# The direction layer and the attention layers in one block, and low parts of two tiles per layer on VectorE

### What does this kernel compute?

```python
# _L1: direction layer, residual = hid
for j in range(2):
    mask = (adj == j + 1).astype(hid.dtype)
    weight = mask / (jnp.sum(mask, axis=-1, keepdims=True) + 1e-13)
    direct_list.append(jnp.einsum('bnm,bmd->bnd', weight, hid))
out = relu(concatenate(direct_list) @ W + b) + residual
out = layer_norm(out, gamma, beta)
# _L2: attention
Q, K, V = x @ Wq, x @ Wk, x @ Wv
w = softmax(where(adj == 0, -inf, Q K^T * scale))
x = layer_norm(x + (w @ V) @ Wo + bo, gamma, beta)
# _L3: two layers k
q, kk = x Wq[k]^T + bq[k], x Wk[k]^T + bk[k]
attn = where(adj == 0, 0, softmax(where(adj == 0, -1e10, q kk^T / scale)))
x = layer_norm(x + (attn @ x) Wc[k]^T, ln_g[k], ln_b[k])
```

### Which lines change?

The five engine programs of the direction layer become functions, which the block of the attention layers calls first; the block and the cleanup between the two are gone. The PSUM buffers of the attention layers are laid out in another order, so that the first layer's first two pieces go to `ps_t`, and waits on the direction layer's semaphores stand where buffers or rows are taken over. The fixed `order[0]` lists the same six pieces in the same order as before. For tiles 6 and 7 of each attention layer, the second half of the low part of the probabilities (two pieces of 256 columns) is written by VectorE instead of GpSimd. In the attention layers' `high` and `low` the bank is also taken from `bank(l, i)`.

```diff
@@ attention_layers @@
-def attention_layers(nc, consts, x_in, x_other, out, stored, mask, xT, qT, v, weights, N):
+def attention_layers(nc, consts, direction, x_in, x_other, out, stored, mask, xT, qT, v, weights, N):
...
-    order[0] = [f for f in order[0] if f not in PROJECTED_BEFORE and f not in [("X", i) for i in range(TURNED_BEFORE // 2)]]
+    order[0] = [("V", 1), ("X", 3), ("V", 2), ("Q", 1, 0), ("Q", 1, 1), ("V", 3)]
...
+    def by_pool(g):
+
+        return g % T < T - 2
+
+    def parts_of(g):
+
+        return 2 * sum(by_pool(i) == by_pool(g) for i in range(g + 1))
...
-        ps_s = [pb(f"ps_s{j}", [P, N]) for j in range(2)]
+        ps_p = pb("ps_p", [P, HALF])
+        ps_o = pb("ps_o", [P, HALF])
+        ps_s = [pb("ps_s0", [P, N])]
         ps_t = pb("ps_t", [P, N])
-        ps_o = pb("ps_o", [P, HALF])
-        ps_p = pb("ps_p", [P, HALF])
+        ps_s.append(pb("ps_s1", [P, N]))
         ring = [ps_p[:], ps_t[:, 0:HALF], ps_t[:, HALF:2 * HALF]]
 
+        def bank(l, i):
+
+            return ring[(base[l] + i + (l == 0)) % RING]
...
         @block.sync
         def _(sp):
+            direction.sync(sp)
+
+            sp.wait_ge(direction.new_done, T)
             for w in weights[1:]:
                 w.sync(sp)
...
+            direction.gpsimd(pool)
             for l, w in enumerate(weights):
...
                 for g in range(l * T, (l + 1) * T):
-                    if g + 1 < (l + 1) * T:
+                    if by_pool(g + 1) and g + 1 < (l + 1) * T:
                         p_low(g + 1)
...
+            direction.scalar(act)
             for l in range(L):
...
-                ps = ring[n % RING]
+                ps = bank(l, i)
                 if n >= RING:
 
                     pe.wait_ge(proj_lo, n - RING + 1)
+                elif n == RING - 1:
+
+                    pe.wait_ge(direction.proj_lo, direction.tiles)
...
+                    else:
+                        pe.wait_ge(direction.new_done, T)
                     for c in range(DC):
...
                     elif k == T // 2 or k == 3 * T // 4:
-                        pe.wait_ge(prob_low_2, 2 * g + 4 * k // T - 1)
+                        pe.wait_ge(prob_low_2 if by_pool(g) else prob_low_3, parts_of(g) - 2 + 4 * k // T - 1)
...
+            direction.tensor(pe)
+
+            pe.wait_ge(direction.out_read, T - 1)
             for l in range(L):
...
         @block.vector
         def _(dve):
+            direction.vector(dve)
             dve.memset(v_hi[:, :, D:D + 1].bitcast(F32), 1.0).then_inc(ones_made, 1)
...
+                if not by_pool(g):
+                    dve.wait_ge(prob_high, 2 * g + 2)
+                    for k in (2, 3):
+                        part = slice(k * T // 4, (k + 1) * T // 4)
+                        dve.tensor_tensor(prob_lo[g % 2][:, part, :], prob[g % 2][:, part, :],
+                                          prob_hi[g % 2][:, part, :].bitcast(F32), ALU.subtract).then_inc(prob_low_3, 1)
@@ direction_layer @@
+class Direction:
+
+
+    def __init__(self, sync, gpsimd, scalar, tensor, vector, out_full, out_read, proj_lo, new_done, tiles):
+        self.sync, self.gpsimd, self.scalar, self.tensor, self.vector = sync, gpsimd, scalar, tensor, vector
+        self.out_full, self.out_read, self.proj_lo, self.new_done, self.tiles = out_full, out_read, proj_lo, new_done, tiles
...
-    with nc.cleanup_on_exit(), ExitStack() as ctx:
+    with ExitStack() as ctx:
...
-        block = ctx.enter_context(nc.Block())
...
-        @block.sync
-        def _(sp):
+        def sync(sp):
...
-        @block.gpsimd
-        def _(pool):
+        def gpsimd(pool):
...
-        @block.scalar
-        def _(act):
+        def scalar(act):
...
-        @block.tensor
-        def _(pe):
+        def tensor(pe):
...
-        @block.vector
-        def _(dve):
+        def vector(dve):
...
+        return Direction(sync, gpsimd, scalar, tensor, vector, out_full, out_read, proj_lo, new_done, NP + NEXT + len(PROJECTED_BEFORE))
@@ graph_net @@
-        direction_layer(nc, "dir", consts, xT, qT, v, fold, x_a, x_b, adj, preload.mask, adj_turned, w_dir_parts, b_dir, gamma1, beta1, N)
+        direction = direction_layer(nc, "dir", consts, xT, qT, v, fold, x_a, x_b, adj, preload.mask, adj_turned, w_dir_parts, b_dir, gamma1, beta1, N)
...
-        attention_layers(nc, consts, x_b, x_a, out, out_stored, preload.mask, xT, qT, v, [fold] + last, N)
+        attention_layers(nc, consts, direction, x_b, x_a, out, out_stored, preload.mask, xT, qT, v, [fold] + last, N)
```

More of the change, by code:

```diff
@@ L233, in attention_layers @@
         ln_c = [sb(f"ln_c{j}", [P, 4]) for j in range(2)]
-        ps_s = [pb(f"ps_s{j}", [P, N]) for j in range(2)]
+        ps_p = pb("ps_p", [P, HALF])
+        ps_o = pb("ps_o", [P, HALF])
+        ps_s = [pb("ps_s0", [P, N])]
         ps_t = pb("ps_t", [P, N])
-        ps_o = pb("ps_o", [P, HALF])
-        ps_p = pb("ps_p", [P, HALF])
+        ps_s.append(pb("ps_s1", [P, N]))
         ring = [ps_p[:], ps_t[:, 0:HALF], ps_t[:, HALF:2 * HALF]]
+        def bank(l, i):
+            return ring[(base[l] + i + (l == 0)) % RING]
         names = ("proj_full proj_hi proj_lo ones_made score_full bias_used shifted turned exp_done prob_high prob_low_1 "
-                 "prob_low_2 out_full out_read has_key_made inv_made stats_part stats_done rstd_part rstd_done normed new_part "
+                 "prob_low_2 prob_low_3 out_full out_read has_key_made inv_made stats_part stats_done rstd_part rstd_done normed new_part "
                  "new_done res_biased last_part last_done")
         (proj_full, proj_hi, proj_lo, ones_made, score_full, bias_used, shifted, turned, exp_done, prob_high, prob_low_1,
-         prob_low_2, out_full, out_read, has_key_made, inv_made, stats_part, stats_done, rstd_part, rstd_done, normed, new_part,
+         prob_low_2, prob_low_3, out_full, out_read, has_key_made, inv_made, stats_part, stats_done, rstd_part, rstd_done, normed, new_part,
          new_done, res_biased, last_part, last_done) = (sem(n) for n in names.split())
```

### What did one profiled run look like?

The page is one execution under the profiler, slowest core; times in us unless marked ns, Lnnn a source line. Parts: engine busy times, 40 slices in busy tenths (PEclk is TensorE's granted clock), DMA queues, the critical chain, the costliest instruction groups (busy, mean ns, idle before and its releaser), DMA issues. The chain is left out here.

```text
span 478.1 us, 9790 instructions; the slowest of 8 cores (473.5 to 478.1 us)
## 1 busy us (share of the span) xinstructions
PE 439.2 (92%) x3792; PEld 387.6 (81%) x3792; DVE 358.9 (75%) x742; ACT 274.2 (57%) x472; POOL 164.1 (34%) x271
## 2 busy tenths in 40 slices
PE   6897999999999999999889997999989999899993
PEld 5785778788787877889768986899978898889983
DVE  5768999999989967776646876667856878667873
ACT  2328899888988887435154663434444555335461
POOL 2120531011021102120001765246770388704885
PEclk9899999999999999999999999999999999999999
DMA  7499410110129022500062302200000000000010
GB/s 223 108 224 194 113 44 3 46 47 2 45 95 265 8 35 89 175 1 2 13 239 90 100 35 79 56 0 1 0 1 2 0 2 1 0 1 3 22 34 34
DMA packets 18830, 29.08 MB, mean 61 GB/s; under 512 B 3544, under 2 KB 13152, under 8 KB 18784
## 3 DMA queue, kind: packets, MB, share of 16 engines
q1 hardware_dynamic: 18768, 28.46, 20.9%
q10 hardware_dynamic: 16, 0.00, 0.0%
HBM read 21.11 MB, written 1.05 MB: 46 GB/s over the span
## 5 line engine op out<-in xcount | busy, mean ns | idle before, releaser
L1625 DVE CUSTOM_DVE_ANT_0 heads_score<-heads_ps_s,bias_bias 128x1024 f32<-128x1024 f32 x64 | 77.8, 1217 | 9.7 <-PE heads_ps_s L1510 9.7
L1446 ACT ACTIVATE heads_prob<-heads_score,heads_row_min 128x1024 f32<-128x1024 f32 x64 | 73.5, 1148 | 19.4 <-DVE heads_row_min L1625 18.1
L1536 PEld LDWEIGHTS heads_ps_t<-ident,heads_prob 128*128 128x128 f32 x512 | 57.9, 140 | 23.0 <-ACT heads_prob L1446 10.7
L1536 PE MATMUL heads_ps_t<-ident,heads_prob 128*128 128x128 f32 x512 | 68.3, 275 | 7.5 <-DVE heads_attT_lo L1645 2.5
L371 PE MATMUL att_ps_o<-v_hi,att_prob_hi 128*128 128x258 f32 x192 | 56.4, 294 | 3.9 <-DVE att_y L549 2.2
L341 ACT ACTIVATE att_prob<-att_ps_t 128x512 f32<-128x512 f32 x48 | 26.1, 596 | 55.9 <-PE att_ps_t L443 55.9
L958 POOL TENSOR_TENSOR bias_bias<-bias_bias,bias_edges 128x1024 f32<-128x1024 f32 x8 | 19.1, 2391 | 111.2 <-DVE bias_bias L944 111.2
L272 POOL TENSOR_TENSOR att_prob_lo<-att_prob,att_prob_hi 128x256 fp32r<-128x256 f32 x48 | 34.8, 747 | 57.4 <-ACT att_prob_hi L346 57.4
L372 PE MATMUL att_ps_o<-v_lo,att_prob_hi 128*128 128x258 f32 x192 | 54.2, 282 | 0.0
L373 PE MATMUL att_ps_o<-v_hi,att_prob_lo 128*128 128x258 f32 x192 | 54.1, 282 | 0.0
L1510 PE MATMUL heads_ps_s<-k_stack,q_stack 96*128 96x512 f32 x128 | 44.9, 433 | 2.5 <-DVE mask L1098 1.6
(11 more groups left out here) (333 smaller groups left out, 1135.2 us busy)
## 6 DMA issues: line engine op xcount, KB each, us to landing
bias_bias<-adj SPq DMA_DIRECT2D x8, 512.0 KB, 3.4
mask<-adj SPq DMA_DIRECT2D x4, 1024.0 KB, 5.4
dir_adj_sb<-adj_turned SPq DMA_DIRECT2D x8, 512.0 KB, 3.6
k_stack<-mask SPq DMA_DIRECT2D x12, 256.0 KB, 5.9
q_stack<-mask SPq DMA_DIRECT2D x6, 384.0 KB, 7.2
mask<-L_gnn_w SPq DMA_DIRECT2D x2, 1024.0 KB, 9.6
x_a<-x SPq DMA_DIRECT2D x4, 256.0 KB, 5.0
out<-x_a SPq DMA_DIRECT2D x8, 128.0 KB, 1.7
```

What stands on the lines that cost most here:

```text
L1446: act.activation(prob[n % 2][:], score[n % 3][:], ACT.Exp, bias=row_min[n % 3][:], scale=-1.0, accum_out=sums[g % 3][:, h:h + 1]).then_inc ...
L1536: mm = pe.transpose(bank("turn", n, k)[:, c * P:(c + 1) * P], prob[n % 2][:, at:at + P], ident[:])
L1625: dve.tensor_tensor_reduce(score[n % 3][:], ps_s[n % 2][:], bias.bias[g % 2][:], 1.0, 3.0e38, ALU.add, ALU.min, row_min[n % 3][:]).then_in ...
```

### What were the times without the change?

| what | value |
|---|---|
| median of 3 runs | 481.78 us |
| the profiled execution | 479.88 us, span of its slowest core 478.1 us |
| spans of the 8 cores | 473.5 to 478.1 us |
| TensorE (PE) busy | 439.2 us, 92% |
| VectorE (DVE) busy | 358.9 us, 75% |
| ScalarE (ACT) busy | 274.2 us, 57% |
| GpSimd (POOL) busy | 164.1 us, 34% |
| granted TensorE clock of the 8 cores | 0.991 to 0.999 |

### What did the forecast say?

The prediction took TensorE to bound the kernel, nearly without a gap, so only gaps could be given back: 2.3 us at the seam plus 1.4 us at layer ends, 3.7 us of 481.78 us, or 478.1 us, between 476.5 and 480.0 us.

### Faster or slower?

The kernel now needs 0.6% less time.

The kernel after takes 478.60 us (median of 7 runs) against 481.36 us before (median of 7): the ratio is 0.994, with a 95% interval of 0.9918 to 0.9961. By the ratio the change makes the kernel about 2.9 us faster. A ratio leaves out executions in which one die ran at a lower clock and took longer, so it is not always the quotient of the two medians.

A forecast was written before the change was run, and what follows sets the result against it.

The forecast's parts named there:

- the block seam is a gap on its path: Between the direction layer's last projection and the attention block's first product: TensorE idles 2.37 us, released only by the seam.
- the next pieces have their inputs: Just behind the seam: all that the next two pieces need is there earlier; at most 0.2 us of new waits.
- The size of the seam: Between the direction layer and attention block: 2.4 us off the path less at most 0.2 us, summed as 2.3 us.
- GpSimd's relief at the layer ends: At two attention layer ends: moving low parts from GpSimd to VectorE gives back about 1.4 us in all.
- the price of 0.7 us per layer end: At a layer end: constants of the last tile but one come some 0.6 to 0.8 us earlier.
- The five waits of 2.4 us together: TensorE's waits for the low part of the next layer's turned rows: all five of this kind add up to 2.4 us.
- a thing that the forecast named and then did not price: On VectorE at layer ends: the added parts make the statistics before come later; no size in the main sum.
- The last layer gains nothing: At the end of the last attention layer: it has no follower, so moving the low parts gains nothing there.

### Why the time is near the forecast, though one of its two terms had the wrong sign

The main cause of the measured gain is the seam between the two blocks. With only the joined block the kernel took 476.77 us against 481.15 us before (ratio 0.9927, about 3.5 us faster). With only the low parts on VectorE it took 481.76 us (ratio 1.0018, about 0.9 us slower). That is 2.6 us by the two ratios, and both parts together measured 2.9 us.

**TensorE bounds the stretch, and the block seam is a gap on its path.** Right. TensorE stood idle for 2.37 us between the direction layer's last product and the attention layers' first, and after the change the one follows 0.12 us behind the other. The forecast that the next pieces have their inputs, so that the work does not turn into new waits, held: from the first product to the first score it took 6.53 us, before 6.62 us.

**The size of the seam, 2.3 us: the idle time of 2.37 us less small new waits.** Too small. On every core the gap itself gave about 2.53 us (2.37 to -0.16 us). The forecast put the idle time to the seam alone. But for 1.52 us of it VectorE was still writing the direction layer's last low part, for which TensorE's next product no longer waits, and 0.86 us came after that; what either would cost without the other is not shown. In addition, three of the 8 cores before the change had their clock granted at 0.50, the 1.2 GHz level, for about 3 us behind the idle time, and took 7.67 us for a stage of 6.6 us. The windows of core 0 of the kernel before (us, busy and count of TensorE, granted clock, DMA share, GB/s):

```profile
287.00:289.00 2.00, 0.00 (x0) 1.00 0.00 0
289.00:290.00 1.00, 0.95 (x7) 0.91 0.00 0
290.00:293.00 3.00, 3.00 (x16) 0.50 0.94 211
293.00:294.00 1.00, 1.00 (x10) 0.88 0.69 61
```

The forecast read the seam on the slowest core alone, where the clock stayed at full. With the joined block no core of any of the four kernels that had it showed the longer stage. On a core with the fall, the seam was worth 2.53 + 1.1 = 3.6 us. Core by core this is measured. How often the fall came in the other executions is not listed, but it seems to have been common: over the executions that the ratio compares, the mean span of a core fell from 475.98 us (21 executions before) to 472.39 us (11 with only the joined block), by 3.6 us, where a core without the fall gained 2.65 us from the direction layer's last product on. That the stages ahead took the same time in both is assumed here.

**GpSimd's relief at the layer ends, 1.4 us gained.** Wrong, and this is the step that failed: the move costs 1.0 us (from the first weighing product to the end 164.23 us before, 165.24 us after). Three things were missed.

First, the price of 0.7 us per layer end was read at the first end and taken twice. There GpSimd began the constants of tile 6, its step of the norm behind VectorE's statistics, 0.63 us after these were ready, and TensorE waited 1.00 us; at the second end it was 0.24 us and 0.63 us. (The five waits of 2.4 us together held three more, of about 0.25 us each, that do not lie at layer ends.) Even with only the low parts of tile 7 moved, the first layer gained 0.53 us and the second 0.03 us.

Second, a thing that the forecast named and then did not price: the two moved parts of tile 6 stand ahead of the statistics of tile 5 in VectorE's order. They take 0.75 us; counted from the first weighing product the statistics of tile 5 come 0.59 us later and its norm 0.56 us later, its affine part on GpSimd follows, and GpSimd is busy with the affine part when the statistics of tile 6 arrive. At the first layer end the freed 1.43 us of GpSimd end in the same wait of TensorE, 0.99 us against 1.00 us. With only tile 7 moved, nothing is put ahead of those statistics, and the first layer takes 45.38 us instead of 45.85 us. This second thing costs no time in the first layer; it takes the gain away.

Third, a thing that the forecast did not see, and the cause of the loss: with GpSimd's parts gone, its affine part of tile 4 starts 0.9 us earlier in the second layer (35.92 instead of 36.81 us behind the layer's first score product) and meets VectorE's product of the inverse of the row sums and `has_key` (1 for a row with any key, else 0). That product of one element per partition has two SBUF inputs and took 0.73 us instead of 0.16 us, until GpSimd's operation was done, and the result row, the low part behind it and TensorE came late: the wait grew from 0.43 to 0.92 us in the second layer and from 0.86 to 1.36 us in the third. With the product written as a tensor_scalar, which takes `has_key` as a scalar per partition, and nothing else changed, it took 0.21 us, and the stretch from the direction layer's last product to the end 181.72 us instead of 182.96 us. This is 1.24 us where the move had cost 1.0 us; what the new form gives without the move was not run. The Trainium skill says in "GPSIMD Engine Reference", section "8. Key points", that GpSimd shares its SBUF interfaces with VectorE, with contention for VectorE instructions in a 2-port mode or with two SBUF inputs. The traces agree for the two forms of this one product: 0.73 us with two tensor inputs and 0.21 us with one.

**The last layer gains nothing.** No layer follows it, and no gain came, as forecast. But the layer lost 0.33 us and the end behind it 0.20 us, by the same product: it took 0.73 us instead of 0.16 us in tile 5 and about 0.5 us instead of 0.3 us in tile 7, and with the tensor_scalar the two take 45.48 and 3.55 us (before 45.61 and 3.63 us).

**The total.** 478.1 us was forecast and 478.60 us measured. The forecast gain was 3.7 us from 481.78 us, the measured one about 2.9 us. That the two are near is luck: a seam sized too small (2.3 against 3.5 us) and a move with the wrong sign (1.4 us gained against 0.9 us lost) partly cancel. The total alone would have confirmed a wrong account of the second part.

### What carries over to other kernels?

A block boundary between two stages costs the idle time of the bound engine, here 1.52 us for the last work of another engine and 0.86 us behind it, and on some cores a fall of its clock after that, so read the seam on every core. Price each layer end from its own rows; here the second had 0.24 us to win where the first had 0.63 us. Moving work from a side engine to another is priced by what then stands behind it in the new queue (here the statistics of the tile before), and by which operations of the relieved engine now start earlier and what they collide with. Where GpSimd works on SBUF at the same time, try a tiny VectorE product on the critical chain with one tensor input and a scalar per partition instead of two SBUF tensors; here that gave 1.2 us.

### What did the runs show of the hardware?

- A VectorE tensor_tensor of 128x1 with two SBUF inputs that started beside a running GpSimd tensor_tensor ended 0.02 us after it: 0.73 us beside one that had just begun, 0.44 and 0.31 us beside one under way, 0.16 us when it came just ahead. A tensor_scalar of the same size took 0.21 to 0.22 us in all 16 places of all 8 cores, whatever GpSimd did, and a scalar_tensor_tensor of 128x256 with a PSUM input, which began in the kernel after at 345.76 us beside a GpSimd operation of 345.74 us, its usual 0.48 us.
- An idle time of TensorE of 2.4 us was followed by the clock's 1.2 GHz level on three of 8 cores in one execution and on six of 8 in another, for some 3 us, at a cost of 1.1 us; the other cores, with the same idle time, kept 2.4 GHz. What decides between them is open.
